# Attention and mixture-of-experts layer on one core: the probability-value products of a step in one undivided block behind both slots of maxima and all four scores

## What was changed

The products of a step are no longer cut into a left and a right half of the columns. All four heads' products over 512 columns run in one block at the end of the step. The second slot of maxima moves ahead of scores 2 and 3, right behind the place of the unit's tasks. The order is then: scores 0 and 1, first slot, task if any, second slot, scores 2 and 3, products. The condition that frees a buffer is the same for each; only where it is met in TensorE's order differs.

```diff
-            def pv(q, side):
+            def pv(q):
                 u, t = q // T, q % T
-                if t == 0 and side == 0:
-                    return
-                cols = slice(side * (HQ // 2), (side + 1) * (HQ // 2)) if t else slice(0, HQ)
                 pe.wait_ge(exp_done, J * (q + 1))
...
                 for j in range(J):
-                    last = nc.tensor.matmul(pv_bank[32 * j:32 * j + 32, cols], v_now[:, (u // 2) % 2, t, j, :],
-                                            p_exp[:, q % 2, j, cols], start=(t == 0),
-                                            stop=(t == T - 1 and side == 1))
-                if side == 1:
-                    last.then_inc(pv_done, 1)
+                    last = nc.tensor.matmul(pv_bank[32 * j:32 * j + 32, :], v_now[:, (u // 2) % 2, t, j, :],
+                                            p_exp[:, q % 2, j, :], start=(t == 0),
+                                            stop=(t == T - 1))
+                last.then_inc(pv_done, 1)
...
                         prepare(*placed(A_ROW, u), score_bank("task", u))
-                if has_pv(s):
-                    pv(s - 1, 0)
+                if has_max(s):
+                    maxima(s, 1)
                 if has_scores(s):
                     scores(s, 2)
                     scores(s, 3)
-                if has_max(s):
-                    maxima(s, 1)
                 if has_pv(s):
-                    pv(s - 1, 1)
+                    pv(s - 1)
```

## The program it belongs to

```python
x = L0_attn_x                                  # (4, 1024, 128)
xn = _layernorm(x, axis=-1)
x = x + _L0_attn_ref(xn, ...) + _L0_ffn_ref(xn, ...)

# inside _L0_ffn_ref: B, S, D = 4, 1024, 128; H = 16 heads of HD = 8
q = _svd_moe(hidden_states, qWm, qU, qS, qV, qb, top_idx, gates) * SCALE
k = _svd_moe(hidden_states, kWm, kU, kS, kV, kb, top_idx, gates)
v = _svd_moe(hidden_states, vWm, vU, vS, vV, vb, top_idx, gates)
q, k, v = (shp(q), shp(k), shp(v))             # (B, H, S, HD)
attn = jax.nn.softmax(jnp.einsum('bhsd,bhtd->bhst', q, k), axis=-1)
ctx = jnp.einsum('bhst,bhtd->bhsd', attn, v)
ctx = ctx.transpose(0, 2, 1, 3).reshape(B, S, D)
out = _svd_moe(ctx, oWm, oU, oS, oV, ob, top_idx, gates)
```

## Where the time went without the edit

| what | value |
|---|---|
| time, median of 3 runs | 1434.15 us (1427.7 to 1434.48) |
| the profiled execution's own time | 1427.13 us |
| its span in the trace | 1425.3 us |
| TensorE matmul busy | 1339.1 us, 94% |
| VectorE busy | 1268.6 us, 89% |
| ScalarE busy | 1202.0 us, 84% |
| GpSimd busy | 248.4 us, 17% |
| chain that ended last | PE 82%, DVE 9%, ACT 3%, issue 3% |

### One profiled run, no edit

The page is one execution under the profiler, slowest core; times in us unless marked ns, Lnnn a source line. Parts: engine busy times, 40 slices in busy tenths (PEclk is TensorE's granted clock), DMA queues, the critical chain, the costliest instruction groups (busy, mean ns, idle before and its releaser), DMA issues.

```text
span 1425.3 us, 31801 instructions
## 1 busy us (share of the span) xinstructions
PE 1339.1 (94%) x12544; PEld 386.9 (27%) x12544; DVE 1268.6 (89%) x1334; ACT 1202.0 (84%) x2347; POOL 248.4 (17%) x428
## 2 busy tenths in 40 slices
PE   3589999999999999999999999999999999999997
PEld 1222222322222322223222232223222232222222
DVE  5889999989999999999899989898999989999980
ACT  3069988888999888898999988788898989999997
POOL 3150021303301003300331101130330100000001
PEclk8589999999999999999999999999999999999999
DMA  5332322311322231322331232231232223222200
GB/s 154 72 79 46 57 57 57 79 41 40 95 54 45 56 72 54 70 52 41 79 79 39 43 71 52 62 78 35 47 81 64 49 57 72 56 42 47 50 2 16
DMA packets 61880, 83.49 MB, mean 59 GB/s; under 512 B 15012, under 2 KB 32932, under 8 KB 61732
## 3 DMA queue, kind: packets, MB, share of 16 engines
q1 hardware_dynamic: 56256, 67.68, 23.3%
q0 software_dynamic: 3792, 12.59, 3.2%
q10 hardware_dynamic: 1684, 1.20, 0.3%
HBM read 66.21 MB, written 14.68 MB: 57 GB/s over the span
## 4 chain that ended last, share of the span: by engine, by line
PE 82%; DVE 9%; ACT 3%; issue 3%; POOL 2%; DMA 1%; ACTq 0%; SPq 0%; DVEq 0%; POOLq 0%
PE psum L820 36%; PE psum L802 23%; PE psum L787 14%; DVE neg_max L1093 6%; ACT p_exp L637 3%; PE psum L836 3%; PE psum L699 2%; PE psum L704 1%; PE psum L829 1%; PE psum L729 1%; DVE ug L1032 0%; PE psum L749 0%; DMA max_k<-k_parts 0%; DMA bias<-in_b_qkv 0%; ACTq L535 0%
## 5 line engine op out<-in xcount | busy, mean ns | idle before, releaser
L1093 DVE TENSOR_REDUCE neg_max<-psum 128x1 f32<-128x1024 f32 x1024 | 1189.6, 1214 | 94.5 <-PE psum L787 92.8
L637 ACT ACTIVATE p_exp<-psum 128x512 f32<-128x512 f32 x2048 | 1101.5, 597 | 141.2 <-PE psum L802 101.9
L820 PE MATMUL psum<-p_exp,v_now 128*32 128x256 f32 (+1 forms) x7680 | 645.6, 408 | 1.6 <-ACT p_exp L637 0.6
L802 PE MATMUL psum<-exp_q,exp_k 50*128 50x512 bf16 x2048 | 451.1, 388 | 19.1 <-ACT p_exp L637 18.3
L787 PE MATMUL psum<-max_k,max_q 48*128 48x512 bf16 x2048 | 428.4, 386 | 31.2 <-DVE neg_max L1093 22.6
L820 PEld LDWEIGHTS psum<-p_exp,v_now 128*32 128x32 f32 x7680 | 152.4, 108 | 368.6 <-ACT p_exp L637 248.9
L802 PEld LDWEIGHTS psum<-exp_q,exp_k 50*128 50x128 bf16 x2048 | 116.5, 93 | 489.7 <-ACT p_exp L637 385.8
L787 PEld LDWEIGHTS psum<-max_k,max_q 48*128 48x128 bf16 x2048 | 104.2, 95 | 56.3 <-DVE neg_max L1093 43.9
L492 POOL TENSOR_TENSOR ctx_all<-heads_sb,sum_inv 128x128 f32<-128x128 f32 x64 | 26.0, 407 | 469.8 <-DVE sum_inv L1100 469.7
L481 POOL CAST top<-neg_max 128x16 bf16<-128x16 f32 x64 | 12.6, 197 | 524.4 <-DVE neg_max L1093 524.4
L836 PE MATMUL psum<-ident,pv_sb 128*128 128x128 f32 x256 | 42.0, 286 | 0.9 <-ACT pv_sb L609 0.8
(11 more groups left out here) (103 smaller groups left out, 413.0 us busy)
## 6 DMA issues: line engine op xcount, KB each, us to landing
max_q<-q_parts SPq DMA_DIRECT2D x64, 192.0 KB
max_q<-q_parts SPq DMA_DIRECT2D x64, 128.0 KB
exp_q<-shift SPq DMA_DIRECT2D x512, 1.0 KB
max_k<-k_parts SPq DMA_DIRECT2D x64, 96.0 KB
exp_q<-q_parts SPq DMA_DIRECT2D x64, 96.0 KB
exp_k<-k_parts SPq DMA_DIRECT2D x64, 96.0 KB
max_q<-q_parts SPq DMA_DIRECT2D x64, 64.0 KB
max_k<-k_parts SPq DMA_DIRECT2D x64, 64.0 KB
```

The source lines that it names most:

```text
L637: nc.scalar.activation(p_exp[:, s % 2, j, :], score_bank("score", J * s + j), ACT.Exp, scale=SCALE).then_inc(exp_done, 1)
L802: nc.tensor.matmul(score_bank("score", n), exp_k[at:at + KX, g % 2, p, kt * 128:(kt + 1) * 128], exp_q[at:at + KX, g % 2, p, half * HQ:(ha ...
L820: last = nc.tensor.matmul(pv_bank[32 * j:32 * j + 32, cols], v_now[:, (u // 2) % 2, t, j, :], p_exp[:, q % 2, j, cols], start=(t == 0), st ...
L1093: nc.vector.tensor_reduce(neg_max[:, mu % 2, col:col + 1], max_slot("max", n), AX.X, ALU.max, negate=True).then_inc(ring_free, 1)
```

## Forecast, written ahead of the run

The prediction took TensorE to set the pace, with VectorE and ScalarE close behind. Of 63 us plus up to 20 us saved it counted 35 us: 1434 - 35 = 1399 us, range 1372 to 1429 us.

## On the chip

Slower: a run takes 3.9% more time than it did.

The changed kernel is slower: 1484.57 us against 1430.93 us, medians of four runs each (the median before of 1434.15 us was of three of its four), ratio 1.0386 with a 95% interval of 1.0362 to 1.041. The profiled execution took 1483.06 us, its span is 1481.2 us. Its mean granted TensorE clock was 0.982, against 0.976 in the profiled execution before, so a lower clock is not the cause.

What follows compares the result with a forecast made beforehand.

Steps and rivals of the forecast that it cites:

- TensorE sets the pace: In steady steps TensorE's half step lasts 1.13 us without a gap; the chain of waits lies on TensorE for 82%.
- the sum: TensorE time saved: 63 us over 448 steps, plus up to 20 us in 64 units; 35 us taken as gained.
- 0.14 us: Products in seven of eight steps: undivided block 1.00 us against twice 0.57 us, saving this much in each of 448 steps.
- the 83 us: Possible saving on TensorE: 63 us from undivided products and up to 20 us at units' ends; a little over two fifths counted.
- the 0.31 us for which a score waits for ScalarE at a unit's start: After a unit's end: the third score's wait may go as the block comes behind all four scores, up to 20 us.
- the reductions then limit the gain: Steps of 2.10 us would outrun VectorE's two reductions of 1.162 us each; gain at most VectorE's 92.8 us idle.
- The strongest way to the other side: Second slot waits for the previous step's reduction: 2.35 against 2.26 us a step, about 1460 us; slower by over 0.5%: 0.12.
- tasks between the slots overlap with the reductions: Where the gain comes, while even steps last nearly as now; 35 us taken as gained overall.

## Afterwards

### Why the prediction was wrong

The main cause is a loop over the ring of three PSUM banks for scores. The fourth score of a step needs the bank of the first, so it waits for ScalarE's exponential of the first; the undivided block of products stands behind the fourth score, and the next step's first score behind the block. First score to exponential 0.41 us, exponential 0.61 us, fourth score 0.43 us, block 0.99 us make 2.44 us, and even steps, those without a task, last 2.45 us where they lasted 2.24 us. With the first exponential of each step cut to half its columns, and nothing else of the order changed, the time fell from 1484.57 to 1408.1 us; with VectorE's reductions cut to half and the exponentials whole it fell only to 1476.93 us. With both cut, an even step took 2.24 us, 0.21 us less for an exponential 0.22 us shorter. With the second slot of maxima put back behind the fourth score, and so into this loop, an even step took 2.67 us, the 0.22 us of the slot more.

- **That TensorE sets the pace, so that less work on it shortens a step or at worst leaves it as it is:** this step failed; the sum had no term for the wait behind the exponential. TensorE's work did fall, and by more than forecast: a step without waits is 1.97 us, an estimate from the trace's rows, against 2.24 us, 0.27 us less, where I had 0.14 us. But the divided block was also what filled the wait for the exponential: one half of it stood ahead of the third and fourth scores and only the other half behind them. Undivided and last, it hides nothing, and 0.48 us of waiting came in for 0.27 us of work saved. In place of a part of the 83 us that the sum held, the kernel lost 53.64 us.
- **That the 0.31 us for which a score waits for ScalarE at a unit's start would go, up to 20 us:** wrong. I read that row as a stall to be removed, of the third score, and took the block behind it to move to a later place. It is the fourth score that waits there, and a unit's first block already stood behind all four scores. It was the same ring at work, in the one place where the kernel before ran the block undivided. In most units that step lasts 2.67 or 2.71 us in both kernels, so nothing was gained in it. After the change an even step has 0.48 us of waiting; in 152 of them all of it is the fourth score's, in 82 the second slot takes 0.18 us of it. ScalarE's idle time ahead of the exponentials rose from 101.9 to 227.0 us.
- **That the reductions then limit the gain:** a bound that was not reached, since there was no gain. VectorE's idle time for the maxima products rose from 92.8 to 116.0 us. With the first exponential halved the reductions came to 32% of the chain of waits, from 7%, at 1408.1 us.
- **The strongest way to the other side, that the second slot of maxima would wait for VectorE's reduction, 2.35 us a step and about 1460 us:** the direction was right, the loop was the wrong one. The loop over the slots (a slot can be written again when the reduction of the one two before it is done) is real: with the second slot moved and the products still divided that loop took 5.03 us for two steps and the kernel 1498.99 us. In the changed kernel the score loop covers it, and taking half of every reduction away gave back 7.6 us.
- **That tasks between the slots overlap with the reductions:** partly so. Steps with a projection fell from 3.27 or 3.31 us to 3.13 or 3.16 us, and the three units in which VectorE prepares the next gating fell by 1.8 to 3.0 us, but a step that turns the maxima rose from 2.73 to 2.94 us.

Taken apart: the undivided block at the end, with the second slot left at its old place, took 1570.2 us; the moved slot with divided products 1498.99 us; both 1484.57 us. Each part costs, and together they cost less than either. Moving the slot takes its 0.22 us out of the score loop; and with one block in place of two the slot loop seems shorter too, since with the first exponential halved, even steps went down to 2.24 to 2.37 us with the slots side by side. With the fourth score alone put behind the block the even step was 2.39 to 2.42 us, but tasks and the first block of a unit waited longer and the kernel took 1531.82 us. An undivided block ahead of the third and fourth scores was not tried, so the loss is shown for a whole block behind them, and not for a whole block as such.

The page's busy share did not show it: TensorE is busy for 94% before and 93% after. The Trainium skill, "Trainium Kernel Development and Optimization", section Performance Expectations, says that matmul busy time is a bad measure of how close a kernel is to its roofline, since matmuls are pipelined. The trace agrees that the share misleads, with 0.48 us of waiting in a 2.45 us step under that 93%. The Trainium skill, "Perfetto Trace Analysis", section Optimization Strategy, says that the same gap coming back over a stretch, on the engine that should be saturated, can mean that there is not enough SBUF or PSUM for the next tile. The trace agrees: in the last 13 steps of the changed kernel, where no maxima are computed, TensorE idles 0.53 us ahead of the fourth score in one even step after the other, and that score waits for one of three banks. A fourth score bank was not tried, as the two slots, the ring and the unit's sums fill all eight.

### What to carry to other kernels

Before work is gathered into one block on an engine that takes its instructions in order, write down each loop that goes through a ring of buffers: producer, consumer, the wait for the bank that the consumer frees, and all that stands in the producer's queue until the next entry. Here a block that was split and placed between a buffer's filling and its reuse filled the wait; moved behind the reuse, its whole length of 1.00 us was added to the loop. A wait that a trace already shows once, where the order happens to be the new one, was here a sign of what the new order does in every step.

### What was not expected of the hardware

Four undivided products (512 columns, float32) take 1.00 us and twice four halves 1.14 us, but by the estimate above the step without waits fell by 0.27 us. A pair of bfloat16 products takes 0.22 us from start to start when bfloat16 follows, and 0.31 to 0.33 us when the float32 block follows; the change has one such passage in a step where there were two. That this passage makes up 0.09 to 0.11 us of the other 0.13 us is worked out from these rows and was not tested by itself. The type and the shape of the tiles change together at that point, so which of them costs the time is not shown.
